# Gathering attention outputs in two blocks instead of four, and adding two heads at once on GpSimd

## What was changed

Gathers come in two blocks of sixteen products: the first four key blocks after unit 22, the last four after unit 3 of the next half. The row sums of the half before are made after unit 12 instead of 19. The maximum tiles run 18 fills ahead instead of 14. GpSimd adds two heads with one instruction of 1024 columns, 10 to a half instead of 20 of 512 columns, and the waits that count these additions follow.

```diff
-        AHEAD = 14
-        BLOCKS = 4
+        AHEAD = 18
+        BLOCKS = 2
         PER = U // BLOCKS
+        GATHER_BEHIND = (22, 3)
         CHUNKS = KC // BLOCKS
-        GATHER_AT = 4
-        BEFORE_SUMS = U - 16 + GATHER_AT
+        BEFORE_SUMS = 13
         ADDED = 6
-        A = HG * (ADDED - 1)
-        RAW_AT = GATHER_AT - 1
+        WIDE = 2
+        STEPS = HG // WIDE
+        A = STEPS * (ADDED - 1)
+        RAW_AT = GATHER_BEHIND[1]
...
-                    if u % PER == GATHER_AT - 1:
-                        if u >= PER:
-                            gather(n, u // PER - 1)
-                        elif n > 0:
-                            gather(n - 1, BLOCKS - 1)
+                    if u == GATHER_BEHIND[0]:
+                        gather(n, 0)
+                    if u == GATHER_BEHIND[1] and n > 0:
+                        gather(n - 1, 1)
...
-                    for h in range(HG):
-                        pool.wait_ge(read_out, place(n, kc * HG + h) + 1)
+                    for step in range(STEPS):
+                        heads = slice(step * WIDE, (step + 1) * WIDE)
+                        pool.wait_ge(read_out, place(n, kc * HG + heads.stop - 1) + 1)
                         if kc > 1:
-                            pool.wait_ge(pool_added, n * A + (HG * (kc - 2) + h + 1))
-                        nc.gpsimd.tensor_tensor(total[:, h, :], prob[0][:, h, :] if kc == 1 else total[:, h, :],
-                                                prob[kc][:, h, :], ALU.add).then_inc(pool_added, 1)
+                            pool.wait_ge(pool_added, n * A + (STEPS * (kc - 2) + step + 1))
+                        nc.gpsimd.tensor_tensor(total[:, heads, :], prob[0][:, heads, :] if kc == 1 else total[:, heads, :],
+                                                prob[kc][:, heads, :], ALU.add).then_inc(pool_added, 1)
...
-                            act.wait_ge(pool_added, (n - 1) * A + HG * max(kc, 1))
+                            act.wait_ge(pool_added, (n - 1) * A + STEPS * max(kc, 1))
```

## What the kernel has to compute

```python
q = heads(layernorm(x) @ Wq.T); k = heads(ctx @ Wk.T); v = heads(ctx @ Wv.T)
scores = einsum('bhqd,bhkd->bhqk', q, k) / sqrt(32)
scores = where(mask, scores, -inf)
out = einsum('bhqk,bhkd->bhqd', softmax(scores), v)
x = x + merge(out) @ Wo.T
# then layernorm, mixing with the previous token, and
x = x + sigmoid(xr @ W_r) * (square(relu(xk @ W_k)) @ W_v)
```

## Where the time went without the edit

| What | Value |
|---|---|
| median of 3 runs | 3144.9 us (3144.18 to 3146.53) |
| the profiled execution: its time, its span | 3143.51 us, 3141.7 us |
| busy over the span: PE / DVE / ACT / POOL | 3039.7 / 2167.1 / 1553.1 / 1772.7 us |
| from 1000 to 2000 us: exponentials on ACT | 1226, busy 620.9 us |
| from 1000 to 2000 us: maximum tiles on DVE | 1227, busy 754.2 us |
| from 1000 to 2000 us: additions on POOL | 766, busy 765.5 + 190.4 us, idle 46.0 us ahead of them |
| from 1500 to 1556 us: PE busy, granted clock | 56.00 us of 56.00, 1.00 |

### One profiled run, no edit

How to read it: one execution, slowest core, us unless ns; L and a number is a source line. 1 busy time by engine, 2 the same in 40 slices (tenths; PEclk the granted TensorE clock), 3 DMA queues, 4 the chain that set the end, 5 groups by cost and what they waited for, 6 DMA issues and landing times. The chain is left out here.

```text
span 3141.7 us, 46798 instructions
## 1 busy us (share of the span) xinstructions
PE 3039.7 (97%) x16048; PEld 2007.1 (64%) x16048; DVE 2167.1 (69%) x3801; ACT 1553.1 (49%) x2894; POOL 1772.7 (56%) x1353
## 2 busy tenths in 40 slices
PE   8999999789999999999999999999986999999998
PEld 6888888545555555555555555555535888888887
DVE  5444455277777777777777777777726777777875
ACT  3222222136666666666666666666653433433442
POOL 0000000049999999999999999999971222222120
PEclk9999999879999999999999999999987999999999
DMA  6655555443232323232323232323203233233221
GB/s 216 214 192 209 190 207 177 153 118 96 69 96 69 96 69 96 69 96 69 96 69 96 69 96 70 96 70 96 59 25 108 67 107 107 64 96 107 91 69 54
DMA packets 209970, 331.20 MB, mean 105 GB/s; under 512 B 40064, under 2 KB 74952, under 8 KB 209800
## 3 DMA queue, kind: packets, MB, share of 16 engines
q1 hardware_dynamic: 209800, 329.06, 34.6%
HBM read 209.20 MB, written 118.10 MB: 104 GB/s over the span
## 5 line engine op out<-in xcount | busy, mean ns | idle before, releaser
L686 DVE TENSOR_REDUCE b_part_max<-b_m 128x1 f32<-128x512 f32 x2048 | 1259.4, 678 | 408.6 <-PE b_m L601 408.6
L643 POOL TENSOR_TENSOR b_acc<-b_acc,b_prob 128x512 f32<-128x512 f32 x1024 | 1276.3, 1301 | 0.0
L672 ACT ACTIVATE b_prob<-b_score 128x512 f32<-128x512 f32 x2048 | 1039.0, 623 | 301.7 <-PE b_score L562 191.3
L562 PE MATMUL b_score<-b_q_stack,b_k_stack 99*128 99x512 f32 x2048 | 843.7, 417 | 14.5 <-DMA b_q_stack<-b_max_half 13.4
L601 PE MATMUL b_m<-b_k_stack,b_q_stack 97*128 97x512 f32 x2048 | 817.0, 408 | 23.5 <-DMA b_k_stack<-mask_rows 23.2
L562 PEld LDWEIGHTS b_score<-b_q_stack,b_k_stack 99*128 99x128 f32 x2048 | 385.9, 189 | 370.4 <-issue 211.2
L574 PE MATMUL b_out<-b_prob,b_v_in 128*32 128x512 f32 x4096 | 494.9, 601 | 1.0 <-ACT b_prob L672 1.0
L601 PEld LDWEIGHTS b_m<-b_k_stack,b_q_stack 97*128 97x128 f32 x2048 | 393.4, 192 | 114.8 <-DVE b_part_max L686 44.4
L643 POOL TENSOR_TENSOR b_acc<-b_prob 128x512 f32<-128x512 f32 x256 | 320.6, 1288 | 133.2 <-ACT b_prob L672 133.2
L252 POOL TENSOR_TENSOR a_rstd<-a_variance,a_power 128x4 f32<-128x4 f32 x16 | 16.2, 1012 | 527.6 <-DVE a_variance L312 527.6
L574 PEld LDWEIGHTS b_out<-b_prob,b_v_in 128*32 128x32 f32 x4096 | 107.1, 109 | 238.8 <-issue 176.5
(11 more groups left out here) (92 smaller groups left out, 2805.2 us busy)
## 6 DMA issues: line engine op xcount, KB each, us to landing
b_q_stack<-q_half SPq DMA_DIRECT2D x192, 256.0 KB, 4.5
b_k_stack<-k_half SPq DMA_DIRECT2D x384, 128.0 KB
q_half<-a_q_out SPq DMA_DIRECT2D x32, 1024.0 KB, 5.4
k_half<-a_k_out SPq DMA_DIRECT2D x32, 1024.0 KB, 5.8
a_x_in<-in_x_dram SPq DMA_DIRECT2D x16, 1024.0 KB, 7.7
a_c_in<-in_ctx_dram SPq DMA_DIRECT2D x16, 1024.0 KB, 5.5
v_rows<-a_v_out SPq DMA_DIRECT2D x64, 256.0 KB, 3.0
b_v_in<-v_rows SPq DMA_DIRECT2D x32, 512.0 KB, 6.8
```

Source lines behind the costliest of these rows:

```text
L562: nc.tensor.matmul(score[place(n, u) % RING][:], k_stack[p][:, h, kc * P:(kc + 1) * P], q_stack[p][:, n % 2, h, :], start=True, stop=True) ...
L643: nc.gpsimd.tensor_tensor(total[:, h, :], prob[0][:, h, :] if kc == 1 else total[:, h, :], prob[kc][:, h, :], ALU.add).then_inc(pool_added, 1)
L672: nc.scalar.activation(prob[kc][:, h, :], score[place(n, u) % RING][:], ACT.Exp).then_inc(read_out, 1)
L686: nc.vector.tensor_reduce(part_max[t % 2][:, col, j:j + 1], bank[:], mybir.AxisListType.X, ALU.max).then_inc(m_free, 1)
```

## On the chip

Run time went up by 1.1%.

The changed kernel takes 3179.7 us (median of 4 runs, 3179.22 to 3180.31) against 3145.7 us before (4 runs): 34.0 us slower, a ratio of 1.0108 with an interval from 1.0091 to 1.0126. The direction was forecast, but the time lies above the range of 3134 to 3175 us.

What follows compares the result with a forecast made beforehand. The prediction took TensorE to bound the attention stage. New waiting of +0.75 us less 0.35 us gave at most +0.4 us a half; it took +0.2, times 64 halves, plus 2 us: about +14, so 3158 us, range 3134 to 3175.

Steps and rivals of the forecast that it cites:

- TensorE bounds the stage: Attention stage: TensorE is the limit, with no idle time at a granted clock of 1.00; a half takes 26.1 us.
- The saved break: TensorE in each half: three interruptions of the score and tile sequence instead of four, saving about 0.35 us a half.
- The long run: Unit 23 to unit 3, 14 tiles: TensorE waits for VectorE, about 0.6 us of new waiting a half.
- five tiles: Unit 23 to unit 3: tiles more than before the change, at 0.14 us each, about 0.6 us of new waiting.
- The eight-unit runs of before: Kernel before: at the end of such a run TensorE already waits for VectorE, 0.30 us in front of a weight load.
- The run of ten: Ten units between breaks, also holding the combining and splitting of the maxima: perhaps 0.15 us of added cost.
- GpSimd's wide additions: GpSimd's additions take about 25 us a half and finish well ahead of unit 12; halving their number moves nothing.
- The 2 us at the end: End of the attention stage: the last gather is twice as long, adding 2 us once.
- the last one of the sum: Total per half: +0.75 - 0.35 = +0.4 us at most, of which the prediction took +0.2.
- The way to a faster time: Attention stage: VectorE's backlog costs only half, the saved break is worth 0.45 us, time 3136 us; faster given 0.27.

## Looking back

### Why the forecast had the direction right and the time too low

The forecast was 3158 us, range 3134 to 3175; the changed kernel took 3179.7 us. The main cause of the 34 us is TensorE waiting for VectorE's reductions of the maximum tiles. Fewer, longer gathers leave longer runs of scores and tiles between them; in a run TensorE makes a tile every 0.47 us, VectorE needs 0.60 us for one, and four banks let TensorE get four tiles ahead. With VectorE's reductions cut to half the columns in both kernels, the changed one took 3111.4 us and the one before 3134.9 us: the waits are worth 68.3 us after the change and 10.5 us before it, 57.8 us of difference, and without them the change gains 23.5 us. 57.8 - 23.5 = 34.3 us is the measured loss. By the halves in the traces, the new waiting is 0.909 us a half (1.011 us after, 0.102 us before), the gain 0.354 us, and the loss 0.555 us.

- **That TensorE bounds the stage: right.** TensorE has next to no idle time there, before and after (999.24 us busy of 1000 after), at a granted clock of 1.00. Its busy time hides the waits; only the distance between starts shows them.
- **The saved break, forecast at about 0.35 us a half: right.** It measured 0.354 us. Up to 0.06 us of that may belong to the wide additions and the earlier maxima, which gained this much a half with the four gathers kept.
- **The long run, forecast at about 0.6 us of new waiting: right in mechanism, a little small.** The run from unit 23 to unit 3 took 7.33 us and with the faster reductions 6.50 us, so it holds 0.83 us of waiting; the run that ends there before the change, with nine tiles in eight units, held 0.16 us, so 0.67 us is new. The forecast's own five tiles at 0.14 us are 0.70 us, and it wrote 0.6. In the trace the tiles slow from 0.47 to 0.60 us at the tenth tile, each behind a wait for VectorE.
- **The eight-unit runs of before: read too broadly.** The forecast took from one run that TensorE waits for VectorE at the end of an eight-unit run. Both waits of a half fall in the one run that has nine tiles; the other three have none.
- **The run of ten, forecast at 0.15 us: right.** It took 5.03 us and with faster reductions 4.87 us.
- **GpSimd's wide additions, forecast to move nothing: right for the changed kernel.** With 512-column additions put back into it, it took 3179.2 us, against 3179.7 us.
- **The 2 us at the end, where the last gather is twice as long: too high.** From the start of the last half but one to the last row sums the attention stage takes 64.2 us in the trace after and 63.3 us in the one before, 0.9 us more.
- **The step that failed is the last one of the sum.** The terms gave "+0.75 - 0.35 = +0.4 us a half at most", and the prediction then took +0.2. No row stood behind that halving, and the measured loss is 0.555 us a half. Taken whole, the forecast's own +0.4 us over 64 halves and its 2 us at the end would have given 3173 us, still 7 us below the measured time. The rest is the waiting, summed at 0.75 us and measured at 0.909 us: with 0.70 us for the five tiles the sum comes to +0.5 us a half, or 3179 us.
- **The way to a faster time, that VectorE's backlog costs only half and the saved break is worth 0.45 us: refuted.** The waiting cost more than the full sum, and the break was worth 0.354 us.

How the half is cut matters less than how often. The run of nine units held 0.03 us of waiting, so about nine units, each with one tile, pass free after each break. Four breaks thus leave room for 36 units where a half has 32; three leave room for 27, and the rest pays the difference between the two paces. This is a rough count: nine tiles in only eight units already held 0.16 us, and the six fills above 27 (a half has 33, the transposition among them) at 0.13 us each make 0.8 us of the 1.011 us measured. With the three runs evened out to 10, 11 and 11 units the kernel still took 3174.1 us; with one of 17 units 3187.8 us. With the four gathers kept and only the additions and the maxima's lead changed, it took 3140.9 us.

The price of a tile on VectorE, against TensorE's 0.47 us, is thus what decides. The Trainium skill, page "VectorE: DVE Perf Modes", section on the TRN2 errata, gives 120 cycles plus one per element at 0.96 GHz for an operation from PSUM, an estimate of 658 ns for 512 columns and 392 ns for 256. The durations shown in the traces are near it, 679 and 424 ns. A sum of paces should use neither: the spacing of back-to-back reductions of 512 columns, 0.60 us, is below the shown duration, and TensorE's tiles behind a wait come at that spacing.

### What to carry to other kernels

A pause that one engine makes for other work is also the time in which the engine behind it catches up. Before merging such pauses, compare the paces of both sides within the run, not over the whole stage (VectorE is busy 753 of 1000 us after the change, and yet it holds TensorE), and count how many items the buffers leave free after each pause; items beyond that cost the difference of the paces. Where such a sum of a pace and a buffer count stands, take it whole: here a discount without a row behind it put the whole range below the measured time.

### What the runs showed that was not expected

- Half the columns do not halve a reduction: 424 ns for 256 columns and 679 ns for 512, so by a straight line through these two, an estimate, about 169 ns of it does not depend on the columns (679 - 2 x 255).
- With the four gathers kept, the wide additions and the earlier maxima together made the kernel 0.14% faster (0.9977 to 0.9996), while the waiting of scores for ScalarE fell from 27.6 to 0.5 us in 1000 us. Which of the two edits did it stays open; ScalarE's waiting for GpSimd's additions fell from 65.0 to 1.7 us, which points to the additions. In the changed kernel the wide additions alone moved nothing (3179.2 us without them, 3179.7 us with them).
